# Last attention layer of a vision tower: from one image's head groups to query tiles over four images, with h reordered one layer earlier

## The chip, the cores and the metric

The kernel runs on one core of one Trainium2 chip. The metric is the device time of one execution in microseconds (us); the kernel before is given as the median of three runs.

## The reference

A tower of eight layers works on `h`, 32 images of 65 tokens (64 and a class token) of 1024 channels, in float32. Layer 7, the one changed, is a grouped-query attention with 32 query heads and 8 key-value heads of 32 channels, added to `h`:

```
xn = layernorm(h)
q = rope(xn @ wq + bq)          # 32 heads x 32
k = rope(xn @ wk + bk)          #  8 heads x 32
v = xn @ wv + bv                #  8 heads x 32
probs = softmax(q k^T / sqrt(32))      # no mask; head i uses key-value head i // 4
h = h + probs v
```

Layer 1 is an ordinary causal attention with 32 heads and an output projection. Layer 6 is `h + layernorm(h) @ W + low rank part`; layer 8 the same with mixed experts.

## The kernel before

**Data.** `h` lies transposed in SBUF: channels on 128 partitions, 8 channel tiles, and tokens along the free dimension. The 32 images are 8 chunks (`NC`) of 4 images (`CB`), so a tile of a chunk is 128 x 260 (`CT`). A product in float32 quality is three bf16 matmuls: weights and activations are each split in a high part and a rest (`hi`, `lo`). A projection onto 128 channels is 24 matmuls of 128x260, issued in four pieces of six.

**Layer 7 before** (`attend`). The 8 query tiles, 2 key tiles and 2 value tiles of a chunk are projected whole (`fill`, 12 projections) while the attention of the chunk before it runs. `sched` deals the pieces of `fill` into the gaps of the attention by a table of costs. Chunk 0 is projected alone ahead of the loop, and the attention of chunk 7 stands alone behind it. The attention goes by 8 groups; a group `i` is one image (`i // 2`) and 16 heads:
- TensorE: 48 small matmuls for the scores (L2357), into 4 PSUM banks of 65 x 260.
- VectorE: maximum over PSUM (L2239), subtraction of it into SBUF (L2243); ScalarE: exponential (L2307); VectorE: row sums and reciprocal (L2234, L2236); GpSimd: scaling (L2276).
- In four pieces: TensorE transposes probabilities (L2373, "P"), ScalarE copies them out (L2317), TensorE multiplies by values (L2384, "O"). All four matmuls of an O piece write the same 32 output partitions. VectorE adds the result to `h` (L2229).

Each query or key tile is rotated (rope): ScalarE copies the projection with its bias (L2155), GpSimd multiplies it by cosine and by sine (L2177), TensorE adds both with two float32 matmuls (L2122, L2123), ScalarE takes the high part (L2159), VectorE the rest (L2187).

**Layer 1** (`order_of`, `steps_p`, `steps_a`, `steps_v`, `steps_g`, in both kernels alike) is already written by tiles over four images: a step projects the three tiles of four heads and also issues 24 matmuls of the output projection.

**Engines' order.** Each engine executes its own list in order, so an instruction that waits holds all those behind it. Layers are blocks; at the end of a block all engines meet. The DMAs of layer 7's weights are issued by SP inside its block, 1 MB units staged in three slots, and ScalarE and VectorE split each unit.

Of the kernel before, what the change touches and what calls it, by code (L numbers as in the profile page):

```python
# [24 lines left out]
P = 128  # L25
# [131 lines left out]
def build(nc, T):  # L157

    ctx = ExitStack()
    with ctx:  # L160
# [37 lines left out]
        out_done = sem("output_stored")  # L198

# [502 lines left out]
        class Tally:  # L702
# [3 lines left out]
            def __init__(self, name, n=1):  # L706
                self.sem, self.n = sem(name), n

            def at(self, c, k, u=0):
                v = k * self.n + u + 1  # L710
                assert v > 0, (self.sem, k, u)
                return v if c is None else c * (KT * self.n) + v
# [1152 lines left out]
        with nc.Block() as block:  # L1865
            @block.sync
            def _(sp):
# [3 lines left out]
                sp.dma_start(w_enc, T["enc"].rearrange("p (k n) -> p k n", k=KT)).then_inc(w_in[5], 16)  # L1871
# [4 lines left out]
            def _(v):  # L1876
                split_xn(v, 0, None)
                v.wait_ge(w_in[5], 64)
# [32 lines left out]
        with nc.Block() as block:  # L1911
            @block.vector
            def _(v):
                with v.Fori(0, NC, 2) as even:
                    for slot in range(2):
# [3 lines left out]
                        c1 = following(v, c)  # L1919
                        ln_v1(v, n, h_chunk(c1))  # L1920
# [27 lines left out]
            def _(pe):  # L1948
                with pe.Fori(0, NC, 2) as even:
# [36 lines left out]
        units = []  # L1986
        for dst, name, n, per in ((w_q, "q_w", D, 2), (w_k, "k_w", 256, KT), (w_v7, "v_w", 256, KT)):
            units += units_of(dst, T[name].rearrange("p (k n) -> p k n", k=KT), n, per)
        units = list(enumerate(units))
        NQ7, NR7, TAIL = 12, 10, 2  # L1990
        o = W_AT + KT * D + 2 * KT * 256
        q0_at, k0_at, vT7, raw_at = o, o + CW, words(o + CW + 2 * CT, 2, CT), o + CW + 4 * CT
        assert raw_at + 2 * CT <= STAGE_AT
        q1_at, k1_at = STAGE_AT, STAGE_AT + CW
        s3_at = k1_at + 2 * CT
        assert s3_at + 3 * GH * S <= STAGE_AT + SLOTS * STAGE_W
        o = STAGE_AT + SLOTS * STAGE_W
        v7 = [words(o + i * CB * 256, CB, 256, rows=S) for i in range(2)]
        o += 2 * CB * 256
        tcos = [words(o + i * CT, CT) for i in range(2)]  # L2000
        tsin = [words(o + (2 + i) * CT, CT) for i in range(2)]
        o += 4 * CT
        pt7 = [words(o + i * QT * S, QT * S, rows=S) for i in range(2)]
        o += 2 * QT * S
        mx7 = [words(o + 16 * i, GH, rows=S) for i in range(3)]
        sum7 = [words(o + 48 + 16 * i, GH, rows=S) for i in range(3)]
        assert o + 96 <= XS1_AT
        raw = [words(raw_at + i * CT, CT) for i in range(2)]
        v7_all = [words(STAGE_AT + SLOTS * STAGE_W + i * CB * 256, CB, 256) for i in range(2)]
        pt7_all = [words(o - 2 * QT * S + i * QT * S, QT * S) for i in range(2)]  # L2010
# [7 lines left out]
        qs7 = [parts(at, KT, CT) for at in (q0_at, q1_at)]  # L2018
        ks7 = [parts(at, 2, CT) for at in (k0_at, k1_at)]
        s7 = [words(s3_at + i * GH * S, QT, QT, S, rows=S) for i in range(3)]  # L2020
        g_ps, r_ps = PS[:, 7, 0:CT], PS[:, 0, 0:CT]
        pt_ps, o_ps = PS[0:S, 5, 0:QT * S], PS[:, 6, 0:QT * S]


        fill = []
        for m in range(NQ7):
            fill += [("gemm", m, i) for i in range(4)]
            if 1 <= m <= NR7:
                fill.append(("rope", m - 1, 0))
            if m == 3:  # L2030
                fill.append(("mean", 0, 0))
            if m == 7:
                fill.append(("var", 0, 0))
# [20 lines left out]
        for what, m, _ in fill:  # L2054
            if what != "gemm":
                r_before[what, m] = last
                last = (what, m)
# [619 lines left out]
```

## Time and profile before

| what | us |
|---|---|
| median of three runs (4862.03 to 4871.34) | 4864.1 |
| the profiled execution | 4869.64 |
| its span | 4867.9 |
| layer 7: from the end of layer 6 (3558.6) to its last matmul and addition (4378.8) | 820.2 |

The span is the part of the execution between the first and last instruction recorded; around it lies 1.7 us. Layer 7 is a sixth of the span. A stretch with a granted clock below 1 is one in which TensorE ran for a part of the time at 1.2 GHz rather than 2.4 GHz.

### The profile page before, as it was taken

Reading aid. Unit: us, or ns where it says so; the run is one execution under the profiler, and the core shown is the slowest. Engines: PE = TensorE matmul, PEld = TensorE weight load, DVE = VectorE, ACT = ScalarE, POOL = GpSimd, SP = SyncE. Lnnn points to the kernel's source line nnn. Section 1 sums busy time; section 2 is a strip of 40 time slices with the busy share of each in tenths; the row PEclk is TensorE's granted clock in tenths of the full one; section 3 lists DMA queues with packets and bytes.
Section 4 is the critical chain, followed back from the end, with each engine's and each line's share of the span. In section 5 each row is a group of like instructions: output and inputs, shape, how many; then the busy total and the mean of one; then the engine's idle time right before and its main releaser. Section 6 shows DMA issues by size and latency. Waiting matters only on the chain. (4 is left out here: it accounts for less than half of the span.)

```text
span 4867.9 us, 85841 instructions
## 1 busy us (share of the span) xinstructions
PE 3826.7 (79%) x34498; PEld 2974.7 (61%) x34498; DVE 3306.8 (68%) x3191; ACT 1484.4 (30%) x2765; POOL 1287.1 (26%) x750
## 2 busy tenths in 40 slices
PE   0389999999989878666776667759978888886888
PEld 0267777777777677544444444436756666665776
DVE  8877666666656654659999999986655554555444
ACT  1343333323210033115444445431123333331000
POOL 2323333333300000005555556540012232320000
PEclk9789999999989999779999989989989999988999
DMA  0321000000110000010000000010010000002000
GB/s 26 119 92 35 28 28 20 28 29 28 75 41 0 0 0 9 0 39 36 36 36 35 9 26 36 35 66 10 0 52 2 2 2 2 2 4 81 19 19 27
DMA packets 31778, 138.01 MB, mean 28 GB/s; under 512 B 3756, under 2 KB 20792, under 8 KB 21848
## 3 DMA queue, kind: packets, MB, share of 16 engines
q1 hardware_dynamic: 31448, 133.35, 7.3%
q8 instruction: 238, 3.90, 0.3%
q14 instruction: 92, 0.75, 0.0%
HBM read 108.58 MB, written 23.70 MB: 27 GB/s over the span
## 5 line engine op out<-in xcount | busy, mean ns | idle before, releaser
L1724 POOL TENSOR_TENSOR arena<-arena 128x1040 f32<-128x1040 f32 x256 | 629.1, 2458 | 1288.0 <-POOLq L1652 860.0
L1822 PE MATMUL banks<-arena 128*128 128x260 f32 x2048 | 568.3, 426 | 223.1 <-DVE arena L1757 222.3
L1822 PEld LDWEIGHTS banks<-arena 128*128 128x128 f32 x2048 | 405.8, 207 | 382.4 <-DVE arena L1757 318.1
L871 PE MATMUL banks<-arena 128*128 128x260 bf16 x4608 | 608.0, 281 | 37.5 <-DVE arena L683 23.3
L325 PE MATMUL banks<-arena 128*128 128x260 bf16 x2048 | 571.7, 279 | 52.2 <-DVE arena L379 20.5
L1745 DVE TENSOR_TENSOR_SCAN arena<-banks,arena 128x1040 f32<-128x1040 f32 x256 | 591.8, 2312 | 8.1 <-issue 4.8
L326 PE MATMUL banks<-arena 128*128 128x260 bf16 x2048 | 566.9, 277 | 0.0
L327 PE MATMUL banks<-arena 128*128 128x260 bf16 x2048 | 566.7, 277 | 0.0
L1785 ACT ACTIVATE banks<-arena 128x256 f32<-128x256 f32 x1024 | 425.8, 463 | 375.7 <-DVE arena L1745 375.7
L871 PEld LDWEIGHTS banks<-arena 128*128 128x128 bf16 x4608 | 435.5, 99 | 150.0 <-ACT arena L934 36.5
L2115 PE MATMUL banks<-arena 128*128 128x260 bf16 x2304 | 316.8, 285 | 39.3 <-DVE arena L379 22.7
L1757 DVE TENSOR_TENSOR arena<-arena 128x1040 f32<-128x1040 f32 x256 | 330.7, 1292 | 8.8
L2177 POOL TENSOR_TENSOR arena<-arena 128x260 f32<-128x260 f32 x160 | 108.4, 697 | 713.5 <-ACT arena L2155 713.5
L2115 PEld LDWEIGHTS banks<-arena 128*128 128x128 bf16 x2304 | 215.9, 101 | 98.6 <-DVE arena L379 23.1
L1012 POOL TENSOR_TENSOR arena<-arena 65x1040 f32<-65x1040 f32 x64 | 139.5, 2180 | 505.4 <-DVE arena L959 505.4
L325 PEld LDWEIGHTS banks<-arena 128*128 128x128 bf16 x2048 | 201.1, 98 | 113.9 <-issue 43.9
L262 DVE TENSOR_TENSOR arena<-arena,banks 128x2080 f32<-128x2080 f32 x65 | 150.4, 2314 | 126.9 <-PE banks L302 119.4
L962 DVE TENSOR_REDUCE arena<-arena 65x16 f32<-65x1040 f32 x64 | 78.9, 1233 | 229.6 <-ACT arena L920 229.6
L2187 DVE TENSOR_TENSOR arena<-banks,arena 128x260 bf16<-128x260 f32 x80 | 34.2, 427 | 293.8 <-ACT arena L2159 293.8
L326 PEld LDWEIGHTS banks<-arena 128*128 128x128 bf16 x2048 | 203.7, 99 | 38.6 <-issue 1.0
L327 PEld LDWEIGHTS banks<-arena 128*128 128x128 bf16 x2048 | 200.1, 98 | 33.4
L266 DVE TENSOR_REDUCE arena<-arena 128x260 f32<-128x2080 f32 x49 | 187.0, 3816 | 23.4 <-ACT arena L290 23.4
(270 smaller groups left out, 6760.1 us busy)
## 6 DMA issues: line engine op xcount, KB each, us to landing
arena<-bc_scratch SPq DMA_DIRECT2D x8, 4160.0 KB, 13.7
arena<-h_scratch SPq DMA_DIRECT2D x16, 1040.0 KB, 4.8
arena<-in_qkv_w SPq DMA_DIRECT2D x12, 1024.0 KB, 6.9
h_scratch<-arena SPq DMA_DIRECT2D x1, 8320.0 KB, 22.8
out_h<-arena SPq DMA_DIRECT2D x8, 1040.0 KB, 4.6
arena<-in_base_w SPq DMA_DIRECT2D x8, 1024.0 KB, 8.1
h_scratch<-arena SPq DMA_DIRECT2D x6, 1040.0 KB, 3.9
arena<-h_scratch SPq DMA_DIRECT2D x1, 6240.0 KB, 18.7
```

The lines of the kernel that those rows point to most:

```text
L262: v.tensor_tensor(dst, src, over_tiles(ps), ALU.subtract).then_inc(LV.done("center"), 1)
L266: v.tensor_reduce(s2, sq.rearrange("p k t -> p t k"), AX.X, ALU.add).then_inc(LV.done("sumsq"), 1)
L325: pe.matmul(out, w_of(k, 0), x_of(k, 0), start=first and k == 0, stop=False)
L326: pe.matmul(out, w_of(k, 0), x_of(k, 1), start=False, stop=False)
L327: mm = pe.matmul(out, w_of(k, 1), x_of(k, 0), start=False, stop=last and k == kts - 1)
L871: mm = pe.matmul(g_ps, w[:, kt, w_part, col:col + P], xs[0][:, x_part, kt, :], start=kt == 0 and w_part + x_part == 0, stop=kt == KT - 1 a ...
L1724: g.tensor_tensor(st[i % ST], ux[:, m, :].unsqueeze(1).broadcast_to([P, UN, CT]), words(BC_AT + slot * BC_W + q * UW, UN, CT), ALU.mult).t ...
L1745: v.tensor_tensor_scan(st_flat[i % ST], da_flat[i % 2], st_flat[i % ST], 0.0, ALU.mult, ALU.add).then_inc(V.done(f"scan{m}_{q}"), 1)
L1757: v.tensor_tensor(st_flat[i % ST], st_flat[i % ST], words(BC_AT + slot * BC_W + SSM * CT + q * UW, UW), ALU.mult).then_inc(V.done(f"hc{m}_ ...
L1785: ins = a.activation(da[i % 2][:, k, :, 1:], x, ACT.Exp, scale=neg_a[:, m, q * UN + k:q * UN + k + 1])
L1822: mm = pe.matmul(y_ps, ident, st[i % ST][:, k, :], start=False, stop=q == NU - 1 and k == UN - 1)
L2115: mm = pe.matmul(g_ps, w[:, k, w_part, f * P:f * P + P], xs[p][:, x_part, k, :], start=k == 0 and w_part + x_part == 0, stop=k == KT - 1 a ...
```

## The change

- Channels of `h` are permuted from layer 7 on (`ORDER`): tile 4f+u now holds, at rows 32j+d, what tile 4f+j held at rows 32u+d. The host permutes layer 7's and 8's weights and the output to suit.
- In layer 6, SP waits for each finished chunk, stores it to DRAM (1040 KB), waits for that, and loads it back by four DMAs of 32 partitions each with j and u exchanged (contiguous runs of 1040 bytes). VectorE in layer 6 waits for this at every second chunk, by a count that lags by one or more chunks.
- Layer 7 is rewritten by steps in the manner of layer 1. A step projects one query tile (4 heads by 4 images); on even steps also a key or value tile ("extra"). Step k computes the scores of tile k-1, the exponential, sums and scaling of tile k-2, and P, O and the addition to `h` of tile k-3. There are 64 steps and three more at the end, with no separate projection of chunk 0 and no separate attention of chunk 7.
- Softmax: ScalarE copies the scores to SBUF, VectorE takes the maximum there, GpSimd subtracts it. Rope: GpSimd cosine only, TensorE one rotation matmul of the unmultiplied tile, VectorE does the sine product, the addition, the high part and the rest.
- O: the four matmuls of a piece write four different strips of 32 partitions.
- Weights are staged by 256 output columns instead of by input rows; TensorE begins when the key unit is there.

```diff
+            def _(sp):
+                for c in range(NC):
+                    sp.wait_ge(V.sem, V.at("res7", c))
+                    sp.dma_start(hD[c].rearrange("p (k t) -> p k t", k=KT), h_chunk(c)).then_inc(turn_out, 16)
+                    sp.wait_ge(turn_out, 16 * (c + 1))
+                    for j in range(4):
+                        sp.dma_start(A[32 * j:32 * j + 32, c * CW:(c + 1) * CW].rearrange("p (f u t) -> p f u t", f=2, u=4),
+                                     hD[c].rearrange("(u d) (f j t) -> j d f u t", u=4, f=2, j=4)[j]
+                                     ).then_inc(turn_in, 16)
...
+        EXTRA = {0: "k", 2: "v", 4: "k", 6: "v"}
+        LN_AT_STEP7 = {0: "lnsum", 4: "sumsq", 6: "scale", 7: "split"}
+        def order7(t):
+            ln = [(LN_AT_STEP7[t], 0, 0)] if t in LN_AT_STEP7 else []
+            first = [("turn", 0, 0)] if t in (3, 7) else [("mean", 0, 0)] if t == 1 else [("var", 0, 0)] if t == 5 else []
+            if t in EXTRA:
+                rope = [("rope", 1, 0)] if EXTRA[t] == "k" else []
+                items = ([("extra", 0, 0), ("P", 0, 0)] + ln + [("extra", 0, 1), ("extra", 0, 2), ("P", 1, 0), ("O", 0, 0),
+                          ("exp", 0, 0), ("sum", 0, 0), ("norm", 0, 0), ("extra", 0, 3), ("P", 2, 0), ("O", 1, 0),
+                          ("gemm", 0, 0)] + rope + [("gemm", 0, 1), ("P", 3, 0), ("O", 2, 0), ("gemm", 0, 2),
+                          ("gemm", 0, 3), ("O", 3, 0), ("ctx", 0, 0)])
             else:
+                items = ([("gemm", 0, 0)] + first + [("P", 0, 0)] + ln + [("gemm", 0, 1), ("P", 1, 0), ("O", 0, 0),
+                          ("exp", 0, 0), ("sum", 0, 0), ("norm", 0, 0), ("gemm", 0, 2), ("P", 2, 0), ("O", 1, 0),
+                          ("gemm", 0, 3), ("P", 3, 0), ("O", 2, 0), ("O", 3, 0), ("ctx", 0, 0)])
+            items += [("S", 0, 0), ("top", 0, 0), ("rope", 0, 0)]
...
+                elif what == "top":
+                    a.wait_ge(s7_done.sem, s7_done.at(c, k - 1))
+                    await_(a, p7, c, k - 5, 3)
+                    a.activation(s7[(k - 1) % 4], s_ps, ACT.Copy).then_inc(copy7.sem, 1)
+                elif what == "exp":
+                    a.wait_ge(sub7.sem, sub7.at(c, k - 2))
+                    a.activation(s7[(k - 2) % 4], s7[(k - 2) % 4], ACT.Exp).then_inc(exp7.sem, 1)
...
+                elif what == "top":
+                    v.wait_ge(copy7.sem, copy7.at(c, k - 1))
+                    v.tensor_reduce(mx7[(k - 1) % 4], s7[(k - 1) % 4], AX.X, ALU.max).then_inc(max7.sem, 1)
+                elif what == "rope":
+                    n = k // 4 if x else k
+                    v.wait_ge(rot7[x].sem, rot7[x].at(c, n))
+                    v.tensor_tensor(turned7[2 + x].rearrange("p (b s) -> p b s", b=CB),
+                                    r_ps.rearrange("p (b s) -> p b s", b=CB),
+                                    const("sin_k" if x else "sin_q").unsqueeze(1).broadcast_to([P, CB, S]), ALU.mult
+                                    ).then_inc(rs7[x].sem, 1)
+                    v.wait_ge(rs7[x].sem, rs7[x].at(c, n))
+                    v.wait_ge(rc7[x].sem, rc7[x].at(c, n))
+                    v.tensor_tensor(turned7[x], turned7[x], turned7[2 + x], ALU.add).then_inc(rr7[x].sem, 1)
+                    dst = (ks7 if x else qs7)[n % 2]
+                    v.wait_ge(rr7[x].sem, rr7[x].at(c, n))
+                    v.tensor_copy(dst[:, 0], turned7[x]).then_inc(rh7[x].sem, 1)
+                    v.wait_ge(rh7[x].sem, rh7[x].at(c, n))
+                    v.tensor_tensor(dst[:, 1], turned7[x], dst[:, 0], ALU.subtract).then_inc(rl7[x].sem, 1)
...
+                if what == "top":
+                    a = k - 1
+                    g.wait_ge(max7.sem, max7.at(c, a))
+                    g.tensor_tensor(s7[a % 4], s7[a % 4], heads16(mx7[a % 4]), ALU.subtract).then_inc(sub7.sem, 1)
```

## Rows read from the trace of the kernel before

**Rows 1.** Busy time by stretch: layer 6, start, chunk 0 alone, a round, the end.

```profile
3312.30:3558.60 246.30, 245.68 (x1756) 175.76 (x1754) 160.95 (x135) 25.33 (x31) 0.00 (x0) 1.00 0.00 0
...
3632.30:3730.30 98.00, 81.20 (x1055) 64.40 (x1054) 53.45 (x57) 34.21 (x65) 28.77 (x28) 0.90 0.01 2
...
4318.30:4378.80 60.50, 47.86 (x842) 39.86 (x839) 36.93 (x44) 23.32 (x47) 15.41 (x8) 0.83 0.01 2
3580.70:3632.30 51.60, 46.60 (x344) 37.03 (x346) 22.20 (x19) 15.01 (x28) 14.67 (x20) 0.95 0.01 1
3558.60:3580.70 22.10, 0.00 (x0) 0.00 (x0) 11.55 (x9) 10.54 (x6) 0.00 (x0) 0.57 0.73 284
```

**Rows 2.** Timeline of TensorE in layer 7, around and in its third round.

```profile
3828.24 0.65 PE L2384 MATMUL banks<-arena 128*32 128x65 f32 x8 [0.93 <-DVE arena L2229]
...
3836.16 0.92 PE L2357 MATMUL banks<-arena 32*65 32x65 bf16 x48 [2.93 <-issue]
3837.01 5.04 PE L2115 MATMUL banks<-arena 128*128 128x260 bf16 x24
...
3863.94 0.70 PE L2373 MATMUL banks<-arena 65*65 65x65 f32 x4 [6.57 <-ACT arena L2317]
...
3885.86 1.04 PE L2384 MATMUL banks<-arena 128*32 128x65 f32 x8 [2.43 <-DVE arena L2229]
```

**Rows 3.** Timeline of TensorE in one step of layer 1, steady state.

```profile
710.77 0.68 PE L798 MATMUL banks<-arena 32*65 32x65 bf16 x48
...
714.12 0.40 PE L820 MATMUL banks<-arena 65*65 65x65 f32 x4
714.44 0.32 PE L830 MATMUL banks<-arena 128*32 128x65 f32 x8
...
719.88 0.71 PE L885 MATMUL banks<-arena 128*128 128x260 f32 x2
720.42 2.85 PE L871 MATMUL banks<-arena 128*128 128x260 bf16 x24
...
726.64 0.68 PE L798 MATMUL banks<-arena 32*65 32x65 bf16 x48
```

**Rows 4.** Timeline of ScalarE in the same step of layer 1.

```profile
715.71 0.48 ACT L934 ACTIVATE arena<-banks,arena 128x260 f32<-128x260 f32 x1 [0.78 <-PE banks L871]
...
718.03 0.39 ACT L917 ACTIVATE arena<-banks 65x260 f32<-65x260 f32 x1 [1.57 <-PE banks L820]
718.32 1.06 ACT L920 ACTIVATE arena<-arena 65x1040 f32<-65x1040 f32 x1
```

**Rows 5.** One line, L2234: duration in ns as min/median/max, first and last start.

```profile
L2234 DVE TENSOR_REDUCE arena<-arena x64: 1212/1223/1235, 3647.1 to 4370.0; 65x16 f32<-65x1040 f32 x64
```

**Rows 6.** Timeline of GpSimd in the same step of layer 1.

```profile
720.50 0.69 POOL L1021 TENSOR_TENSOR arena<-arena 128x260 f32<-128x260 f32 x1 [1.76 <-ACT arena L934]
721.15 1.93 POOL L1016 TENSOR_TENSOR arena<-arena 65x1040 f32<-65x1040 f32 x1
```

**Rows 7.** Timeline of VectorE in the same step of layer 1.

```profile
720.85 0.36 DVE L967 TENSOR_TENSOR arena<-banks,arena 128x260 f32<-128x260 f32 x1
721.24 2.13 DVE L973 TENSOR_TENSOR arena<-arena 128x260 f32<-128x260 f32 x1
...
723.74 0.43 DVE L978 TENSOR_TENSOR arena<-arena 128x260 bf16<-128x260 f32 x1
```

**Rows 8.** Timeline of VectorE in layer 7: layernorm operations, third round.

```profile
3839.58 3.81 DVE L256 TENSOR_REDUCE arena<-arena 128x260 f32 x1
...
3859.34 2.31 DVE L262 TENSOR_TENSOR arena<-arena,banks 128x2080 f32<-128x2080 f32 x1
```

**Rows 9.** DMA issues: count, size of each, median us from issue to landing.

```profile
arena<-in_qkv_w SPq DMA_DIRECT2D x12, 1024.0 KB, 6.9
...
h_scratch<-arena SPq DMA_DIRECT2D x6, 1040.0 KB, 3.9
```

**Rows 10.** Timeline of VectorE at the start of layer 7, its first weight unit.

```profile
3569.12 2.29 DVE L379 TENSOR_TENSOR arena<-arena 128x2048 bf16<-128x2048 f32 x1 [7.41 <-ACT arena L374]
```

More of the change, by code:

```diff
@@ L2004, in build @@
[L2004 to L2010, printed above, removed]
+        o = W_AT + KT * D + 2 * KT * 256
+        qs7, o = [parts(o + i * CT, 1, CT)[:, 0] for i in range(2)], o + 2 * CT
@@ L2077, in build @@
-        G.layer([f"norm{i}" for i in range(GROUPS)])
-        PE.layer([x for i in range(GROUPS + TAIL) for x in
-                  ([f"S{i}"] if i < GROUPS else [])
-                  + ([f"{x}{i - TAIL}_{u}" for x, u in (("P", 0), ("P", 1), ("O", 0), ("P", 2), ("O", 1), ("P", 3),
-                                                        ("O", 2), ("O", 3))] if i >= TAIL else [])])
-        def round_before(e, steps, name, d):
-            if not (isinstance(d, int) and d == 0):
-                e.wait_ge(steps.sem, steps.prev(name, d))
@@ new lines, in steps7, with there @@
+        def steps7(k0, c):
+            def there(k):
+                return c is not None or 0 <= k < NC * KT
+            for t in range(KT if c is not None or k0 < NC * KT else 3):
+                k = k0 + t
+                for what, x, i in order7(t):
+                    if what in ("S", "top"):
+                        if not there(k - 1):
+                            continue
+                    elif what in ("exp", "sum", "norm"):
+                        if not there(k - 2):
+                            continue
+                    elif what in ("P", "O", "ctx"):
+                        if not there(k - 3):
+                            continue
+                    elif c is None and k >= NC * KT:
+                        continue
+                    yield t, k, what, x, i
+                if c is None and k0 == 0 and t in AHEAD7:
+                    yield t, k, "units", 0, 0
@@ L2204, in _ @@
             def _(sp):
-                for u, unit in units:
+                for u, unit in enumerate(units):
                     stage_sp(sp, u, unit)
@@ new lines, in tiles, with tile @@
+                def tiles(c):
+                    def tile(m):
+                        if m >= 0:
+                            return h_tile(c, m)
+                        return h_tile(c - 1 if isinstance(c, int) else v.snap((c + NC - 1) & (NC - 1)), m + KT)
+                    return tile
+                for u in range(2):
+                    split_v(v, u, units[u])
+                v.wait_ge(turn_in, 16 + 2 * 64)
+                steps7_v(v, None, 0, 0, 0, tiles(0), h_chunk(1))
+                v.wait_ge(turn_in, 16 + NC * 64)
@@ L2399, in build @@
+        for t in (SX, WA, WV, QH):
             t.close()
@@ L2661 @@
 FOURIER = fourier_matrix()
+ORDER = np.array([(4 * (4 * (t8 // 4) + j) + t8 % 4) * HD + d
+                  for t8 in range(8) for j in range(4) for d in range(HD)])
 def kernel(**inputs):
@@ L2675 @@
     h = r.results[0]["out_h"].reshape(NC, P, KT, CB, S)
-    return np.ascontiguousarray(h.transpose(0, 3, 4, 2, 1).reshape(IMAGES, S, D))
+    out = np.empty((IMAGES, S, D), np.float32)
+    out[:, :, ORDER] = h.transpose(0, 3, 4, 2, 1).reshape(IMAGES, S, D)
+    return out
```

598 lines of the change are left out of this document (255 added, 343 removed).

## The prediction

> **What bounds the kernel now.** I first read the busy time by stretch, to see what layer 7's 820.2 us are made of. It is a start of 22.1 us in which TensorE has no weights, 51.6 us in which chunk 0 is projected alone, seven rounds of 98.0 us on average (3632.3 to 4318.3), and 60.5 us in which the attention of chunk 7 runs alone [rows 1]. In a round TensorE is recorded busy for 81 of 98 us at a granted clock of 0.90; VectorE has 53, ScalarE 34 and GpSimd 29. So no engine is full: the round is TensorE's work, plus its waits, plus the time at 1.2 GHz that follows them. The timeline of TensorE shows these waits in one round: 2.93 us at a loop's turn, 6.57 us for a copy of ScalarE that stood behind layernorm work, 2.43 us for an addition of VectorE that stood behind a reduction [rows 2]. Behind the first, 24 matmuls take 5.04 us where 24 of the same form take 2.85 us at full clock [rows 2, 3].
>
> Then I read one step of layer 1 on all four engines, since the new layer 7 is built like it. That step repeats after 15.87 us (710.77 to 726.64) [rows 3]. It projects three tiles and issues an output projection, 96 large matmuls; the new step has 36 on average. What matters is what a step costs when this cover is gone.
>
> **TensorE's work.** By recorded durations, a step of layer 1 is 96 large matmuls (4 x 2.85 = 11.4), scores 0.68, four P at 0.40, four O at 0.32 and two rotations at 0.71: 16.4 us recorded for 15.87 elapsed, since neighbours overlap [rows 3]. The factor is 0.97. A new step: 36 large matmuls 4.3, scores 0.68, P 1.6, O 1.3, 1.25 rotations 0.9: 8.8 recorded, 8.5 elapsed, 68 us a chunk. An O piece costs 0.32 us in layer 1's form (four strips of outputs) and 0.65 in layer 7's (one strip) [rows 2, 3], so 32 pieces save 10 us a chunk; ten float32 rotation matmuls of half 0.71 us go too. This is the floor if nothing else binds.
>
> **The chain through the other engines.** Let s be the start of a step's scores, the last large item of TensorE in it.
> - Scores done s+0.7; ScalarE copies 1040 columns. The change's copy is not in the trace; the nearest row is the exponential of the same shape, 1.06 us [rows 4]. Maximum on VectorE 1.22 [rows 5]. It ends at s+3.1.
> - GpSimd subtracts, 1.93 [rows 6]: s+3.2 to s+5.1.
> - VectorE meanwhile does the sine product, 0.36, and then the addition, two SBUF operands in float32. In layer 1 that addition took 2.13 us, from 721.24 to 723.37, and GpSimd's multiplication ran from 721.15 to 723.08 [rows 6, 7]: it stood until GpSimd was done and then needed 0.3 to 0.4. Here it falls under the subtraction in every step. With high part and rest it ends at s+6.35.
> - The exponential starts when the subtraction is done, s+5.2, and ends at s+6.25. In ScalarE's list the copy of P2 and, on even steps, the bias copy of the extra tile stand behind it.
>
> The Trainium skill says the same of the cause (Advanced Engine Details and Errata, VectorE Performance Modes: the second SBUF port of VectorE is shared with GpSimd, and such operations block each other). By that rule, the trace agrees, every addition that meets a subtraction waits, and without it the rope would end 1.6 us earlier.
>
> Odd step: TensorE has little left when the exponential ends: copy 0.39, P3 0.40, copy 0.39, O3 0.32, with hand-overs 1.6 us. The next scores start at s+7.85. Even step: the extra tile's copy ends 0.5 us after the exponential, and then come four pieces of gemm (2.7), P3, O2 and O3 with hand-overs: s+10.35; with the key's rotation, s+10.85.
>
> **Layernorm.** It runs on VectorE ahead of the row sums. Reductions cost 3.81 us (t=0, 4), subtraction of the mean 2.31 (t=1) [rows 8]; scaling and split I take at 2.31 too (t=6, 7; same 2080 columns), and the three small ones of the variance at 1.35 (t=5; three of about 0.45, the size of the 0.43 of a rest [rows 7]). Behind them, in this order, come the sums (1.45 with a reciprocal that I put at 0.2), scaling on GpSimd (1.93) and the next cosine (0.69) [rows 6]; GpSimd's next subtraction stands behind that cosine, and VectorE's next maximum behind the key rope and the addition to h. The rules above, with E the end of the exponential (1.15 after the subtraction), applied from step to step, each time from the scores before:
> - t=7: rope 6.35, split 8.65, sums 10.1, scaling 12.1, cosine 12.85. Length 7.85.
> - t=0: the subtraction waits for that cosine, 12.85 - 7.85 = 5.0, and ends at 6.95; E 8.1; length 8.1 + 4.6 = 12.7. Reduction to 12.05, sums 13.5, scaling 15.5, key cosine 16.2, key rope 17.5, addition to h 17.95: the next maximum starts at 17.95 - 12.7 = 5.25 instead of 1.85.
> - t=1: subtraction to 8.5, E 9.65, length 11.25. With the mean's 2.31 the cosine ends at 16.3.
> - t=2: subtraction from 16.3 - 11.25 = 5.05, E 8.15, length 12.25. t=3: nothing late, 7.85.
> - t=4: 10.85; its reduction shifts the next maximum to 5.3 as in t=0. t=5: E 9.7, 11.3; cosine 15.4.
> - t=6: subtraction from 4.1, E 7.2, 11.3; its scaling operation is covered by the long step.
> Together 85.4 us a chunk; without any layernorm it would be 4 x 7.85 + 2 x 10.35 + 2 x 10.85 = 73.8.
>
> **Clock.** The plan leaves TensorE idle for 1.5 us in an ordinary step and above 3 us in t=1 and t=5. In the trace a gap of 0.93 us is without trace, and behind 2.43 us an O takes 1.04 instead of 0.65 [rows 2]; summed over the instructions behind it that is about 1.3 us. I charge 1.3 us twice a chunk, together 88.0 us.
>
> **Ends.** Layer 6: a chunk takes 246.3/8 = 30.8 us there and its GpSimd and DMA queues are empty [rows 1], so a store (3.9 us to landing) and four loads (together a megabyte of 1 KB runs; the nearest form took 6.9 us) [rows 9] are hidden for seven chunks. Behind chunk 7 SP still has to issue the store, see it land and issue four loads before the block can end: 3.9 and about 2 for issues, 6 us that nothing covers. Were each of the four loads as slow as 6.9 us in turn, the round of SP would be 34 us against 30.8, and the layer would end some 25 us late in place of 6. I take 6, the store's row being of the very form and the loads spread over the same queues. The waits that VectorE gets in layer 6 and ahead of chunks 0 and 1 of layer 7 hold its whole list, and with it every result that TensorE needs; they ask for loads one or more chunks old, and cost nothing unless SP falls behind as said. Start of layer 7: first unit split at 3571.4, that is 12.8 us behind the start [rows 10]; TensorE can begin with it. 6 + 12.8 = 18.9 instead of 22.1. The first three steps of chunk 0 have no attention in them but six weight splits of 1.91 and 2.29 us: I take 10 us off. Two turns of the loop, with 2.93 idle and 2.3 of slow matmuls behind each [rows 2]: 10.6. The last three steps, only attention, about 7 + 7 + 7 = 21.
>
> **Sum.** 18.9 + 8 x 88.0 - 10 + 10.6 + 21 = 744.5 us for what took 820.2. The profiled execution was 4869.6, so 4793.9; it lies 5.5 above the median of the runs shown, so 4788 us. Of the gain of 76, 59 are rounds (7 x 10 less the loop's turns, which the 98 contain), and 16 the ends: 134.2 us of start, chunk 0 and chunk 7 alone against 18.9 + 78 + 21.
>
> **The rivals.**
> - TensorE stays the bound. For it: it has the most busy time of all, and layer 1 shows hardly a gap with the same order of items [rows 3]. Against it: there 96 large matmuls hide the chain, here 36. At 68 to 72 us a chunk the layer takes 585 to 617 us and the kernel 4629 to 4661; at 4645 I name it.
> - The clock falls in every step. A step idles for 1.5 us at a time, between the 0.93 that shows nothing and the 2.43 that does [rows 2]. It is charged 16 times in the sum; in all 64 steps it is 48 x 1.3 = 62 us more, 4850. The Trainium skill (TensorE: Matmul & The Clock Gate, the section on oscillation) tells of kernels whose short idle pauses between groups of matmuls bring the half clock again and again; by this rule the sum would be 4850.
> - Slower than before: VectorE's list becomes the bound. By counts it has sums, maximum, five ropes of 1.5 us in four steps, layernorm and addition to h, about 58 us a chunk, and about 16 of waiting for GpSimd. If GpSimd's scaling also stops the additions to h and the layernorm operations, 1.9 us in each step more, the chunk is 88 + 15 = 103 and the layer 865: 4909. It decides from 97.5 us a chunk on. Against it: the maximum and the sums are reductions that show one duration, 1212 to 1235 ns, over all 64 groups, whatever GpSimd did beside them [rows 5].
> - The reordering is not hidden: 4788 + 19 = 4807, within the likeliest case's range.
>
> **How the numbers follow.** The likeliest, 0.6: 4788, its own range 4735 to 4840 (81 to 95 us a chunk, and the slow loads). TensorE the bound or near it, 0.14. The clock in every step, 0.14. VectorE the bound, 0.12, of which three quarters end above 4874. About 0.2% (10 us) is what a measurement of this kernel can tell from no change. Faster than 4854: 0.6 + 0.14 + 0.10 = 0.84; slower than 4874: 0.10; between: 0.06. Range 4650 to 4866: it takes in the upper half of the first rival (71 us a chunk and more) and leaves out the bare floor, 0.07, and the slower case, 0.10.
>
> **What would show it.** O pieces of layer 7 at 0.32 us. The rope addition at about 2 us in nearly every step, the subtraction on GpSimd at 1.93 just ahead of it. ScalarE idle before the exponential for GpSimd, and TensorE idle for ScalarE's bias copy of the extra tile on even steps and for the copy of P2 on odd ones. Score groups 8 us (odd) and 10 to 11 us (even) apart, and a chunk of 88. First large matmul of layer 7 at about 3577.5. I am wrong if chunks take under 80 us (then VectorE and ScalarE overlap where I put them in line) or if layer 6 ends more than 10 us later.

## The result and the profile after

The changed kernel takes 4808.6 us (median of 4 runs, 4805.4 to 4816.5) against 4863.7 for the kernel before (its median with a fourth run): a ratio of 0.988, interval [0.987, 0.989]. It is faster by 55 us, where 76 were forecast. Its profiled execution took 4811.6 us, with a span of 4809.4.

The busy time by stretch, kernel after, answers to [rows 1]: layer 6, the start of layer 7 up to its first large matmul, the rest of the first two steps, a whole chunk, and the end.

```profile
3314.90:3561.20 246.30, 245.63 (x1756) 175.71 (x1754) 161.25 (x135) 25.33 (x31) 0.00 (x0) 1.00 0.23 61
3561.20:3579.80 18.60, 0.00 (x0) 0.01 (x1) 3.81 (x5) 3.19 (x2) 0.00 (x0) 0.58 0.87 266
3579.80:3593.40 13.60, 12.44 (x80) 8.89 (x80) 10.59 (x11) 6.46 (x5) 1.55 (x2) 0.82 0.54 180
3836.00:3925.00 89.00, 68.55 (x1093) 53.44 (x1090) 67.75 (x81) 38.37 (x67) 37.33 (x26) 0.92 0.01 2
4298.40:4314.10 15.70, 9.63 (x147) 6.44 (x144) 4.00 (x6) 5.05 (x10) 5.48 (x3) 0.50 0.00 1
```

Layer 6 is as long as before to the tenth of a us, now with a DMA share of 0.23. A chunk of layer 7 takes 89.0 us where a round took 98.0. The layer lasts from 3561.2 to 4314.1, 752.9 us against 820.2. TensorE is busy for 68.6 of the 89 us, as counted (68), so nearly a quarter of the chunk is waiting.

The distances between score groups show where it stands. The length of a step is the distance from the scores before it to its own. From the timeline of TensorE, steps 2 to 7 of the second chunk and steps 0 and 1 behind them, against the forecast:

| step t | 0 | 1 | 2 | 3 | 4 | 5 | 6 | 7 | sum |
|---|---|---|---|---|---|---|---|---|---|
| forecast | 12.7 | 11.25 | 12.25 | 7.85 | 10.85 | 11.3 | 11.3 | 7.85 | 85.4, with clock 88.0 |
| measured | 11.04 | 14.08 | 10.16 | 8.89 | 10.60 | 14.33 | 10.15 | 9.73 | 89.0 |

The sum agrees and its parts do not: steps 1 and 5 are each 3 us too long. The later chunks show the same waits. TensorE in steps 4 and 5 of the fourth chunk (start, duration, engine, line; in brackets the idle time before and what ended it):

```profile
3888.70 0.32 PE L2189 MATMUL banks<-arena 128*32 128x65 f32 x8
3890.26 0.84 PE L2108 MATMUL banks<-arena 128*128 128x260 bf16 x6 [1.24 <-ACT arena L2205]
...
3895.92 0.83 PE L2108 MATMUL banks<-arena 128*128 128x260 bf16 x6
3901.37 1.23 PE L307 MATMUL banks<-arena 128*128 128x260 f32 x2 [4.62 <-DVE arena L2256]
3902.39 0.65 PE L2180 MATMUL banks<-arena 65*65 65x65 f32 x4
```

The O piece costs 0.32 us as forecast [rows 2, 3], and the bias copy of the extra tile (L2205) holds TensorE for 1.24 us. On ScalarE that copy stands behind the exponential (L2229), which waited for GpSimd's subtraction (L2296), as forecast:

```profile
3888.77 1.07 ACT L2229 ACTIVATE arena<-arena 65x1040 f32<-65x1040 f32 x1 [0.84 <-POOL arena L2296]
3889.75 0.46 ACT L2205 ACTIVATE arena<-banks,arena 128x260 f32<-128x260 f32 x1
```

But 4.62 us go to the matmul of the layernorm's variance (L307). It waits for VectorE's sine product (L2256). Both use the same bank of PSUM: the rotation writes it, the sine product reads it, and mean, variance and the turn of the values (L303, L307, L2154) write it next. TensorE issues in order, so everything behind stands too, and the pieces behind run at 1.2 GHz for a while: P takes 0.65 instead of 0.40.

The Trainium skill (PSUM — Partial Sum Buffer, section on bank collisions) asks that two engines' accesses be guarded by bank and quadrant, not by address. The kernel is written so, and the trace shows the price here: the variance waits 4.62 us for the reader of another tile in the bank that it writes.

Why the sine product is late, timeline of VectorE in the same two steps:

```profile
3887.10 1.93 DVE L2262 TENSOR_TENSOR arena<-arena 128x260 f32<-128x260 f32 x1
...
3889.74 3.87 DVE L267 TENSOR_REDUCE arena<-arena 128x260 f32<-128x2080 f32 x1
3893.51 1.24 DVE L2247 TENSOR_REDUCE arena<-arena 65x16 f32<-65x1040 f32 x1
...
3897.80 0.83 DVE L2262 TENSOR_TENSOR arena<-arena 128x260 f32<-128x260 f32 x1 [2.48 <-POOL arena L2309]
...
3899.68 1.22 DVE L2252 TENSOR_REDUCE arena<-arena 65x16 f32<-65x1040 f32 x1
3900.82 0.41 DVE L2256 TENSOR_TENSOR arena<-banks,arena 128x260 f32<-128x260 f32 x1
```

And of GpSimd:

```profile
3886.81 1.93 POOL L2296 TENSOR_TENSOR arena<-arena 65x1040 f32<-65x1040 f32 x1 [0.88 <-DVE arena L2252]
3895.12 1.93 POOL L2300 TENSOR_TENSOR arena<-arena 65x1040 f32<-65x1040 f32 x1 [6.38 <-DVE arena L2249]
3897.01 1.33 POOL L2309 TENSOR_TENSOR arena<-arena 128x260 f32<-128x260 f32 x2
```

Read it downwards: the 3.87 us reduction, the row sums behind it, GpSimd's scaling behind the sums, the key's cosine behind the scaling, the key's addition behind the cosine (2.48 us idle), the maximum behind that, and only then the sine product for which TensorE waits. Every link was in the forecast except the last. The first line belongs to it too: the addition of 1.93 us, blocked by GpSimd's subtraction, stands in VectorE's list ahead of the reduction.

The costs, groups of TensorE from 3600 to 4250 us, 650 of the layer's 753 us (busy, mean ns, then idle time before them and what ended it); the groups of the runs below are taken from the same stretch:

```profile
L2108 PE MATMUL banks<-arena 128*128 128x260 bf16 x2112 | 301.5, 287 | 35.6 <-ACT arena L2205 26.9 <-issue 8.7
L2180 PE MATMUL banks<-arena 65*65 65x65 f32 x924 | 101.8, 237 | 12.1 <-POOL arena L2300 6.6 <-ACT arena L2222 4.9
L2154 PE MATMUL banks<-arena 128*65 128x128 f32 x60 | 9.3, 278 | 22.6 <-DVE arena L2256 22.6
L307 PE MATMUL banks<-arena 128*128 128x260 f32 x14 | 8.6, 717 | 32.0 <-DVE arena L2256 32.0
L303 PE MATMUL banks<-arena 128*128 128x260 f32 x14 | 7.6, 637 | 26.3 <-DVE arena L2256 26.3
```

The sine product holds TensorE for 22.6 + 32.0 + 26.3 = 81 us, three times the 26.9 of the bias copy. For the turn that is 1.5 us each of 15 times, for mean and variance 3.8 and 4.6 us each of seven. Two more views answer to [rows 6, 7] and [rows 9]: the rope's addition over all groups (ns, minimum, median, maximum), and the DMA issues of the kernel after (count, size, median us to landing).

```profile
L2262 DVE TENSOR_TENSOR arena<-arena x80: 429/1925/2075, 3588.6 to 4293.6; 128x260 f32<-128x260 f32 x80
```

```profile
h_scratch<-arena SPq DMA_DIRECT2D x14, 1040.0 KB, 3.9
...
arena<-h_scratch SPq DMA_DIRECT2D x32, 260.0 KB, 4.8
```

### The profile page after: what moved, and what is told of

The parts are those of the page before. It is cut to its first block and busy times, and to the rows that moved or that the text cites. A ratio compares the mean times of both kernels' runs of the same rounds, so it can differ in the third digit from the quotient of the medians.

```text
span 4809.4 us, 85378 instructions
## 1 busy us (share of the span) xinstructions
PE 3720.3 (77%) x34338; PEld 2870.7 (60%) x34338; DVE 3427.3 (71%) x3367; ACT 1513.4 (31%) x2749; POOL 1357.4 (28%) x734
## 5 line engine op out<-in xcount | busy, mean ns | idle before, releaser
L1013 POOL TENSOR_TENSOR arena<-arena 65x1040 f32<-65x1040 f32 x64 | 139.5, 2180 | 504.4 <-DVE arena L960 504.4
L2300 POOL TENSOR_TENSOR arena<-arena 65x1040 f32<-65x1040 f32 x64 | 123.4, 1927 | 315.9 <-DVE arena L2249 315.9
L257 DVE TENSOR_REDUCE arena<-arena 128x260 f32 (+1 forms) x49 | 187.7, 3831 | 8.5 <-PEq L1866 5.5
## 6 DMA issues: line engine op xcount, KB each, us to landing
arena<-bc_scratch SPq DMA_DIRECT2D x8, 4160.0 KB, 13.7
```

The costliest lines, as they stand in the source:

```text
L257: v.tensor_reduce(s1, src.rearrange("p k t -> p t k"), AX.X, ALU.add).then_inc(LV.done("sum"), 1)
```

## The experiments

Layer 7 is measured from the last addition of layer 6 to its own last; "a chunk" is the mean of the six inner ones by score groups. "Behind layer 7" goes on to the end of the span. Each run was made beside runs of the kernel before (medians 4866.8 to 4868.8 us).

| kernel | median us | ratio, interval | layer 7 | chunk | behind layer 7 |
|---|---|---|---|---|---|
| before | 4863.7 | 1 | 820 | 98.0 | 489.4 |
| before again | 4869.6 | 1.000 [0.999, 1.001] | 819.5 | | 488.6 |
| after | 4808.6 | 0.988 [0.987, 0.989] | 752.9 | 89.8 | 495.4 |
| after again | 4812.9 | 0.988 [0.985, 0.991] | 753.0 | 89.8 | 501.7 |
| bank later | 4786.1 | 0.983 [0.981, 0.985] | 728.4 | 86.8 | 503.9 |
| VectorE subtracts | 4808.9 | 0.988 [0.986, 0.990] | 756.8 | 91.1 | 507.4 |
| O in one strip | 4852.4 | 0.997 [0.996, 0.998] | 793.7 | 95.0 | 494.8 |
| last transfer | 4809.0 | 0.989 [0.987, 0.991] | 746.2 | 89.8 | 491.8 |
| rope first | 4854.2 | 0.997 [0.995, 0.999] | 804.0 | 95.2 | 497.2 |
| sum of squares earlier | 4812.6 | 0.988 [0.985, 0.990] | 743.0 | 88.7 | 510.7 |
| rope first, bank later | 4850.5 | 0.996 [0.995, 0.998] | 798.5 | 95.2 | 496.6 |
| three together | 4750.2 | 0.976 [0.974, 0.979] | 690.6 | 83.1 | 497.0 |
| mean behind sums | 4746.1 | 0.975 [0.972, 0.977] | 691.7 | 83.0 | 491.2 |
| all layernorm behind sums | 4742.1 | 0.974 [0.971, 0.977] | 677.1 | 81.1 | 505.1 |

**Bank later.** On TensorE and ScalarE the mean and variance matmuls (and their copies) come behind P1 and O0 in their step, the turn ahead of P1, instead of behind the first piece of the projection.

```diff
+            if late and first:
+                items.remove(first[0])
+                items.insert(items.index(("P", 1, 0)) + (0 if first[0][0] == "turn" else 2), first[0])
```

> One edit to the changed kernel: on TensorE and ScalarE the layernorm matmuls of steps t=1 and t=5 come after the first O piece instead of right after the first piece of gemm, and the turn of the values (t=3, 7) after the second piece of gemm. VectorE's list stays. Theory of the chain (TensorE's list stands for 4.66 us at a matmul whose PSUM bank VectorE still reads, and everything behind it comes late): steps t=1 and t=5 shrink from 14.1 and 14.3 us to about 12, t=3 and t=7 by about 0.7, a chunk from 89 to 83, the kernel from 4809 to about 4760. Rival (VectorE's list as a whole is the bound): its list is unchanged, so a chunk stays within 1 us of 89 and the kernel at 4800 to 4810.

4786.1 us: layer 7 lost 24.5 us, about half of what I expected, and the rival (no change) falls. Away from the turns of the loop, steps 1 and 5 of the inner chunks took 12 to 13.2 us, and steps 2 and 6 grew by up to 0.7. The groups of TensorE in it:

```profile
L2183 PE MATMUL banks<-arena 65*65 65x65 f32 x954 | 105.0, 237 | 21.7 <-POOL arena L2303 19.1 <-ACT arena L2225 2.6
L2192 PE MATMUL banks<-arena 128*32 128x65 f32 x1896 | 80.3, 244 | 35.1 <-ACT arena L2225 22.1 <-ACT arena L2217 9.0 <-issue 2.9
...
L2157 PE MATMUL banks<-arena 128*65 128x128 f32 x60 | 9.3, 278 | 9.0 <-DVE arena L2259 9.0
L307 PE MATMUL banks<-arena 128*128 128x260 f32 x16 | 7.7, 576 | 9.3 <-DVE arena L2259 9.3
L303 PE MATMUL banks<-arena 128*128 128x260 f32 x14 | 7.0, 596 | 6.3 <-DVE arena L2259 6.3
```

The 81 us of bank waits fell to 25. Of the 56 removed, 24.5 arrived at the end; the rest stands elsewhere, ahead of P (L2183) for GpSimd's scaling, 19.1 us instead of 6.6, and ahead of O (L2192) for ScalarE's copies (L2225 of the probabilities, L2217 of the values), 31 us instead of 10. The bank wait is a cause, and it covered others.

**VectorE subtracts.** VectorE takes the maximum over PSUM and subtracts it, as the kernel before did; ScalarE's copy and GpSimd's subtraction go.

```diff
-                    a.activation(s7[(k - 1) % 4], s_ps, ACT.Copy).then_inc(copy7.sem, 1)
...
-                    v.tensor_reduce(mx7[(k - 1) % 4], s7[(k - 1) % 4], AX.X, ALU.max).then_inc(max7.sem, 1)
+                    v.tensor_reduce(mx7[(k - 1) % 4], s_ps, AX.X, ALU.max).then_inc(max7.sem, 1)
+                    v.tensor_tensor(s7[(k - 1) % 4], s_ps, heads16(mx7[(k - 1) % 4]), ALU.subtract).then_inc(sub7.sem, 1)
...
-                    g.tensor_tensor(s7[a % 4], s7[a % 4], heads16(mx7[a % 4]), ALU.subtract).then_inc(sub7.sem, 1)
```

> The softmax part of the change is undone: VectorE takes the maximum over PSUM and subtracts it itself (1.17 and 1.24 us in the old layer 7), no copy by ScalarE, no subtraction on GpSimd. Theory of the chain: the shifted scores are there 3.2 us after the scores start instead of 5.1, and the rope's addition drops from 1.93 to 0.43 us as GpSimd is silent there; ordinary steps shrink by 1 to 1.6 us, a chunk from 89 to 75 to 79, the kernel to 4700 to 4730. Rival (VectorE's occupancy is the bound): its list gains 1.24 us and loses 1.5 of waiting in each step, a chunk stays at 86 to 89 and the kernel at 4785 to 4809.

No gain: the theory missed by about 80 us and more. The rival had the kernel's time (4785 to 4809), though its 86 to 89 us a chunk became 91.1. The addition did fall to its own length, by its line's durations, and TensorE's bank waits rose; two views of this kernel:

```profile
L2261 DVE TENSOR_TENSOR arena<-arena x80: 429/431/834, 3584.2 to 4295.8; 128x260 f32<-128x260 f32 x80
```

```profile
L307 PE MATMUL banks<-arena 128*128 128x260 f32 x14 | 8.6, 718 | 41.0 <-DVE arena L2255 41.0
L303 PE MATMUL banks<-arena 128*128 128x260 f32 x14 | 8.1, 678 | 35.4 <-DVE arena L2255 35.4
```

This confirms what blocked the addition: with no subtraction on GpSimd beside it, the median is 0.43 us instead of 1.93. The Trainium skill's rule that I had cited (Advanced Engine Details and Errata, VectorE Performance Modes) agrees. It does not show that the blocked addition cost nothing, since the edit changes two things in VectorE's list: each addition is 1.5 us shorter, and each step has a subtraction of 1.24 us more. In the fourth chunk, from the start of the scores of step 3 to the end of the sine product in step 5, both kernels take 17.5 us. The reduction starts 4.7 us behind these scores instead of 6.0, and what it gained is lost again ahead of the sine product, which has 2.5 us of maximum and subtraction in front of it instead of 1.2. The even steps shrank by 0.95 us. So the sine product comes later against the scores of its own step. Steps 1 and 5 grew by 0.6 and 0.9 us against the table of steps above, and by up to 2.5 later.

**O in one strip.** The four matmuls of an O piece write one strip of partitions again. Its result lands in other places than the reference wants, so the run serves for its time alone.

```diff
-                        mm = pe.matmul(o_ps[32 * j:32 * j + 32, x * S:(x + 1) * S],
+                        mm = pe.matmul(o_ps[32 * x:32 * x + 32, j * S:(j + 1) * S],
```

> The four matmuls of an O piece write one strip of 32 output partitions, as in the old layer 7 (the context lands in other places than the reference wants, so this part of the output is another). Each piece then takes 0.65 us on TensorE instead of 0.32, 10.6 us a chunk of TensorE's work from start to start. Theory of the chain: only O2 and O3 lie behind the exponential, about 0.6 us a step, so a chunk grows by about 5 us and the kernel to 4850. Rival, TensorE is the bound after all: all 10.6 us show, 4893. Rival, TensorE has slack everywhere: 4809 to 4815.

As the theory has it, and neither rival: layer 7 takes 40.8 us more, the kernel 43.8, most of the 55 us of the change. An O piece takes 0.65 us again, 32 x 0.33 = 10.6 us a chunk of TensorE's time, of which 5.2 arrive. Without this part the change would be worth 3 parts in 1000.

**Last transfer.** The reordering of chunk 7 is issued by layer 7's SP behind the first weight units, instead of at the tail of layer 6.

```diff
+                    if u == SLOTS:
+                        reordered_back(sp, NC - 1)
```

> SP loads chunk 7 back within layer 7, behind the first three weight units, instead of within layer 6; layer 6 ends with the issue of the store. If the 7.33 us that VectorE stands at the end of layer 6 are SP's wait for that store and the four issues, the first large matmul of layer 7 comes 6 to 7 us earlier and the kernel is at 4802. Rival: layer 7's weights now share the queues with the loads and come later by as much, no gain, 4809.

The first large matmul, timeline of TensorE in this kernel:

```profile
3570.32 5.01 PE L2112 MATMUL banks<-arena 128*128 128x260 bf16 x24 [13.10 <-DVE arena L380]
```

That is 12.5 us behind the end of layer 6 (3557.85) instead of 18.6: the 6 us that nothing covers are confirmed, and the weights did not come later by as much, as the rival had it. Layer 7 is 6.7 us shorter. The median, 4809.0 where 4802 were expected, does not show it; the four runs lie between 4798.0 and 4815.8.

**Rope first.** VectorE makes the query's rope ahead of the maximum.

```diff
-            items += [("S", 0, 0), ("top", 0, 0), ("rope", 0, 0)]
+            items += [("S", 0, 0)] + ([("rope", 0, 0), ("top", 0, 0)] if by_vector else [("top", 0, 0), ("rope", 0, 0)])
```

> Edit: VectorE makes the query rope of a step (sine product, addition, cast) ahead of the maximum of the scores instead of behind it; nothing else is changed. Theory (TensorE's mean and variance matmuls, and the turns, stand for the bank of PSUM that VectorE's sine product reads): the sine product starts about 1.2 us after the scores of the step instead of 3.1, the addition takes 0.43 us instead of 1.93 because GpSimd is silent then, and the maximum and so the exponential come about 0.9 us later. TensorE's waits of 4.6 us in the steps t = 1 and t = 5 shrink by about 1.7 each, the 1.5 us ahead of the turns vanish, the exponential takes some back: 2 to 4 us a chunk, near 4780 us. Rival (the chain maximum, subtraction, exponential, transpose sets each step): 0.9 us more in each of eight steps, 96 us a chunk, near 4865 us.

The theory named the right consequences and lost: every bank wait is gone (0.7 us are left) and every addition takes 0.43 us, yet layer 7 is 51 us longer. The rival's 96 us a chunk is what came, 95.2, with a mechanism larger than its 0.9 us a step. Groups of TensorE, then of ScalarE, in this kernel:

```profile
L2108 PE MATMUL banks<-arena 128*128 128x260 bf16 x1958 | 308.1, 307 | 86.3 <-ACT arena L2205 78.9 <-issue 7.4
L2180 PE MATMUL banks<-arena 65*65 65x65 f32 x860 | 97.4, 241 | 41.0 <-ACT arena L2222 38.4 <-POOL arena L2300 1.1
```

```profile
L2229 ACT ACTIVATE arena<-arena 65x1040 f32<-65x1040 f32 x55 | 58.8, 1069 | 110.8 <-POOL arena L2296 110.8
```

TensorE's 27 us of waiting for the bias copy (L2205) became 79. In ScalarE's list that copy stands behind the exponential (L2229), which waits 110.8 us for the subtraction (21.0 in the changed kernel). VectorE in one step of it shows why:

```profile
3861.05 0.43 DVE L2256 TENSOR_TENSOR arena<-banks,arena 128x260 f32<-128x260 f32 x1 [0.85 <-PE banks L2149]
3862.57 0.43 DVE L2262 TENSOR_TENSOR arena<-arena 128x260 f32<-128x260 f32 x1 [1.09 <-POOL arena L2309]
...
3863.71 1.23 DVE L2252 TENSOR_REDUCE arena<-arena 65x16 f32<-65x1040 f32 x1
```

The addition waits for the cosine, that stands behind GpSimd's scaling, and the maximum, which needs none of them, stands behind the addition: it ends at 3864.9, 5 us behind the end of the scores (3859.8). Odd steps shrank to 8.8 us and even ones grew to 14 to 16.

**Rope first and bank later**, with the last transfer.

> Edit: the rope ahead of the maximum, the mean and variance matmuls one step later, and the last reordering left out of the tail of layer 6. Theory: the three gains stand at different places (the turns and the addition's 1.5 us; the bank waits of steps 1 and 5; the start of layer 7), so about 80 us a chunk and 6 us at the start: near 4735 us. Rival (once the bank wait is gone the exponential's chain sets the steps, and the rope ahead of the maximum makes it 0.9 us longer): 88 to 90 us a chunk, near 4800 us.

The rival again: 95.2 us a chunk, as with the rope alone. Once the exponential's chain sets the steps, moving the mean and variance matmuls is worth nothing; the 5.6 us that layer 7 is shorter than with the rope alone fit the transfer, which took 6.7 off alone.

**Sum of squares earlier.**

```diff
-        LN_AT_STEP7 = {0: "lnsum", 4: "sumsq", 6: "scale", 7: "split"}
+        LN_AT_STEP7 = {0: "lnsum", 3: "sumsq", 6: "scale", 7: "split"}
```

> Edit: only VectorE's sum of squares of the layer norm moves from step 4 of a chunk to step 3, so that its queue in step 4 is shorter; the matmuls stay in steps 1 and 5. Theory (TensorE waits for VectorE's sine product, and VectorE is late with it in step 5 because of the 2.3 us reductions ahead of it): step 5 goes from 14.3 to about 9.5 to 10.5 us, steps 3 and 4 take 1 to 2 us of it back: 2 to 4 us less a chunk, near 4785 us. Rival (only the sum of VectorE's work in a chunk counts, wherever it stands, or the wait is set by the exponential's chain): no difference, 4809 us.

Step 5 fell from 14.3 us to 9.3 in most chunks (10.7 and 11.5 in the second and third), as the theory says, but step 4 rose from 10.6 to 13.7. Groups of TensorE:

```profile
L2180 PE MATMUL banks<-arena 65*65 65x65 f32 x928 | 103.2, 238 | 34.9 <-POOL arena L2300 26.7 <-ACT arena L2222 7.6
L307 PE MATMUL banks<-arena 128*128 128x260 f32 x14 | 4.9, 433 | 10.3 <-DVE arena L2256 10.3
```

The variance matmul's wait fell from 32.0 to 10.3 us, and P's wait for GpSimd's scaling rose from 6.6 to 26.7: I read this as the reduction now delaying the row sums on which the next step's P depends. Layer 7 is 9.9 us shorter; the median of the whole shows none of it.

**Three together**: bank later, VectorE subtracts, last transfer.

> Edit: three of the earlier edits at once: the mean and variance matmuls one step later, the subtraction of the maximum on VectorE, and the last reordering left out of the tail of layer 6. Theory: alone, VectorE's subtraction shortened the even steps by 0.95 us and lengthened the bank wait of the odd ones; with the mean and variance matmuls moved away from that wait only the first effect is left, so a chunk takes 80 to 83 us (85 to 89 with the first edit alone) and layer 7 starts 6 us earlier: near 4745 us. Rival (the subtraction is on no path once the matmuls have moved): no more than the first edit alone with 6 us for the start, near 4780 us.

83.1 us a chunk and 4750 us, as the theory had it. VectorE's subtraction, worth nothing alone, is worth 3.7 us a chunk with the matmuls moved (86.8 to 83.1). TensorE still waits 47.5 us at the shared bank, and steps 1 and 5 still take 13 us and more, so this is not the end of that wait. The costs are not additive: each edit pays only where the wait behind it does not take over.

**Mean behind sums.** On top of the three, the mean and variance operations of VectorE and ScalarE stand behind the row sums and the exponential. The first pair of lines is VectorE's, which now follows the moved order too.

```diff
-            for t, k, what, x, i in steps7(k0, c):
+            for t, k, what, x, i in steps7(k0, c, True):
...
-                items.insert(items.index(("P", 1, 0)) + (0 if first[0][0] == "turn" else 2), first[0])
+                items.insert(items.index(("P", 1, 0)) if first[0][0] == "turn" else items.index(("norm", 0, 0)) + 1, first[0])
```

> Edit: on top of the three edits together (83.5 us a chunk, 4750 us), the subtraction of the mean and the small variance operations stand behind the row sums on VectorE, and their copies behind the exponential on ScalarE; TensorE's list is as before. Theory (what is left of steps 1 and 5, 13.5 us each, is TensorE's wait for the sine product, and that is late because VectorE itself stood in its list for the mean or the variance): the sums come 1.4 to 2.3 us earlier, the waits of 2.5 us shrink, a chunk takes 79 to 82 us: near 4730 us. Rival (VectorE's list is full, only the order of its work changes): 83.5 us a chunk, 4750 us.

The rival: 83.0 us a chunk, the same. These are not the operations that make the sine product late.

**All layernorm behind sums.**

```diff
+            if late and ln:
+                items.remove(ln[0])
+                items.insert(items.index(("norm", 0, 0)) + 1, ln[0])
```

> Edit: as the run before it, and the two long reductions (3.8 us each), the scaling and the split also stand behind the row sums and scaling in their step. Theory (the sums and GpSimd's scaling gate the transposes of the next step, as the waits for GpSimd's scaling say): these waits vanish, but the next maximum, and with it the exponential, stands behind a 3.8 us reduction as before, so a little less: 78 to 82 us a chunk, near 4725 us. Rival (the maximum's chain sets the end as in the run with the rope ahead of the maximum): 85 us and more, above 4760 us.

The fastest version, 4742.1 us, 0.985 of the changed kernel that ran beside it (4812.9), where 4725 were expected; the 81.1 us a chunk lie in the range of the theory (78 to 82). Layer 7 takes 677.1 us, 13.5 less than with the three. Groups of TensorE in it:

```profile
L307 PE MATMUL banks<-arena 128*128 128x260 f32 x16 | 6.0, 458 | 12.9 <-DVE arena L2265 12.9
```

Step 5 fell from 13.0 to 13.9 us in the run before it to 9.3 or 9.4 in most chunks, step 1 from 13.5 or more to between 10.2 and 11.7, and step 0 took 1.1 us of that back. With the run that moved the sum of squares alone, where step 5 fell as far, this points to the 3.8 us reductions ahead of the sums; the scaling and the split moved too and were not told apart from them. The difference of 4 us between the last two medians is not beyond their intervals; layer 7's own time is.

**The two kernels again.**

> Edit: none, the changed kernel again. It shows how far layer 7's stretch (752.9 us) and layer 8's (463.0) repeat. Theory (layer 7 repeats closely, and what differs between kernels in layer 8 is the phase of TensorE's clock and of the loop's turns): layer 7 within 3 us, layer 8 anywhere from 457 to 476 us. Rival (layer 8's time belongs to the kernel): layer 8 within 1 us of 463.0.

> Edit: none, the kernel before again. From the end of layer 7 to the end of the span it took 489.1 us in its one profile, while the changed kernel and its variants took 491 to 511 us, on average 499, with the same instructions. The whole kernel gained 55 us where layer 7 alone gained 67. Theory (something of the change is given back outside layer 7): again 488 to 490 us behind layer 7, and 820 us for layer 7. Rival (the stretch varies from execution to execution whatever the kernel): anywhere from 491 to 511 us, with a span that much above 4868 us.

Layer 7 repeats to 0.1 us for the changed kernel (752.9, 753.0) and within 1 for the one before. What comes behind it does not: 495.4 and 501.7 us with the same kernel, so the rival that ties it to the kernel falls. Yet the kernel before took 489.4 and 488.6, below all twelve profiles of the changed kernel and its variants (491.2 to 510.7). Groups of TensorE in layer 8 for the router's small matmuls, first the kernel before, in its second profile, then the changed kernel:

```profile
L2540 PE MATMUL banks<-arena 128*128 128x4 f32 x128 | 16.9, 264 | 11.0 <-DVE arena L2467 11.0
```

```profile
L2514 PE MATMUL banks<-arena 128*128 128x4 f32 x128 | 18.3, 272 | 13.8 <-DVE arena L2441 10.6 <-issue 3.0
```

The code of layer 8 is the same. The changed kernel has 3.0 us of "issue" at the router, time in which TensorE waits for nothing that the profile shows; the kernel before has none there in either profile, and in all twelve profiles it is 2.9 to 6.1 us. The timeline of the changed kernel shows such a wait in the third chunk of layer 8, in the midst of the router's sixteen matmuls, with large matmuls of 0.42 us each instead of 0.27 behind it, at a granted clock of 0.50, the 1.2 GHz level:

```profile
4466.44 0.51 PE L2514 MATMUL banks<-arena 128*128 128x4 f32 x4
4468.73 2.43 PE L2514 MATMUL banks<-arena 128*128 128x4 f32 x12 [1.78 <-issue]
...
4471.19 0.42 PE L327 MATMUL banks<-arena 128*128 128x260 bf16 x1
```

From this router group to the next it takes 60.7 us, where the kernel before took 55.5 in its first profile and 55.5 in its second. That is 5.2 of the 6.0 us by which the stretch is longer. Why TensorE has to wait there is open; no run tells it apart.

## Why the prediction was right or wrong

The direction and the range held, and the size within 21 us of the 76. The sum of a chunk, 88 us, came out by luck, from errors that cancel. By its steps:

- **TensorE's work**, 68 us a chunk: recorded 68.6. O at 0.32: shown, and worth 5.2 us a chunk by the run with one strip. It was the floor, and 68 is not what set the time.
- **The chain through the other engines**: the exponential's chain is real. It sets the even steps, shown by the bias copy's 1.24 us and by the run with the rope first, where it took over the layer. The addition of 1.9 us under GpSimd's subtraction came in median as priced. It was not what TensorE's scores waited for (0.8 us of idle time stands ahead of them in the whole layer), but it stands ahead of the reduction on the way to the late sine product. What it costs there is open, since the run with VectorE's subtraction put 1.24 us in place of the 1.5.
- **The failed step** is in the rules by which steps 1 and 5 were composed: "E 9.65, length 11.25" and "E 9.7, 11.3" let TensorE wait for the exponential alone. They measured 14.1 and 14.3. I left out that mean, variance and turns share a PSUM bank with the rotation and so wait for the sine product, which stood in VectorE's list behind the maximum. It is 81 us of idle in the 650 us looked at; moving the matmuls alone gave 24.5 back.
- **Steps 0, 2 and 6** were planned too long by 1.7, 2.1 and 1.2 us, and step 4 by 0.3. The step before each was longer than planned, so, as I read it, less of the lists' lag was left. So 5.9 us too little in steps 1 and 5 and 2.9 in steps 3 and 7, which have the turn's wait of 1.5 us, met 5.2 too much here and the 2.6 of clock that lie in steps 1 and 5: 89.0 against 88.0. The right sum is no proof of the plan's parts.
- **Clock**: 1.3 us twice a chunk. The granted clock of the chunk is 0.92, and low pieces follow the two long waits, as planned. Behind the 4.62 us the next five pieces took 4.35 us where the same pieces take 2.79 in the steps without a long wait, so an estimate is 1.6 us, and some 0.5 more in the variance's own matmuls (1.23 us). 1.24 us of idle leave the next pieces at 0.83 to 0.84 for six matmuls, full speed. So the rival with the half clock in every step did not come.
- **Turns of the loop**, 10.6 us: a step of 16.7 instead of 11.0, but the next 8.8 instead of 14. The six inner chunks took 539.0 us where 6 x 88.0 + 10.6 = 538.6 were planned, and this too is luck: a turn cost about 0.5 us in its two steps and 0.6 in the one behind, not 5.3, and the chunks took 88.8 to 91.0 us instead of 88.
- **The ends** hold most of the excess of layer 7. From the first large matmul to the last scores of the first chunk it took 82.1 us where 78 were planned, so the 10 us credited there were 4 too many; the last steps took 24.1 instead of 21. The seven chunks between took 628.0 where 626.6 were planned.
- **Start and reordering**: 18.6 against 18.9, hidden for seven chunks, with four loads of 4.8 us. TensorE's first large matmul came at 3579.8, not 3577.5: 2.6 us of that the layers ahead were late, as the kernel before is, too, by 2.0 in its second profile.

The sum of the missing 17.6 us of the profiled pair (75.7 forecast, 58.1 seen): 8.4 in layer 7, 2.6 ahead of it, 6.1 behind it, 0.5 outside the span. Two theories of mine fell on the way: that the rope belongs ahead of the maximum, and that the mean operations hold the sums. A third, that the chunk shrinks to 75 to 79 us once GpSimd no longer blocks the addition, fell as a forecast; what the block alone costs stays open.

## What to carry to other kernels

When work is interleaved by steps, list for each PSUM bank its users in order: an engine that issues in order waits at a shared bank for the slowest reader, whatever that reader waited for. Price a chain by every engine's list, and expect that a removed wait uncovers the next: here 56 us of waits gave 24.5, and an edit worth nothing alone gave 3.7 us a chunk beside another. Put the long operations that nobody needs soon (3.8 us reductions) behind the short ones that others wait for. When the total comes out right, compare the parts.

## What the hardware showed that I had not expected

- Behind layer 7 the same code took 491 to 511 us over twelve profiles of the changed kernel and its variants, 6 us apart for one kernel, and 489 in both profiles of the kernel before, while layer 7 repeats to 0.1 us. Effects of a few us in one layer are better read in that layer's stretch.
- A turn of the loop in layer 7, 5.7 us late at first, was nearly all made up in the next step: 16.7 us instead of 11.0, then 8.8 instead of 14. I take it that the other engines' lists went on meanwhile. In the fastest version, where step 1 is shorter, it was not made up (16.4 and 16.6 us, then 11.1 and 11.5).
